# Attention stage: a new order of the work on a tile, and the sum of squares on VectorE

## The diff under test

In attention the order of the work of a tile is changed on all engines, and with it the order of the uses of the three shared banks: the second half of the scores stands directly behind q and k on TensorE, the late probabilities come behind them, the product for v ahead of their weighing, the turned q and k and g ahead of the output product. The scaling of the last two groups of probabilities moves one step later. `prob`, `top`, `sums` and `inv` have 12 places in place of 8 (groups 4 to 7 alternate by tile), and `v_pad` four in place of two. The norms are split: on POOL into the reciprocal deviation and the root mean square, on VectorE into `front` and `centre`; the sum of squares is one pass of VectorE in `centre` in place of a Square on ScalarE. The sums of the arithmetic are otherwise as they were. The diff, cut to its core:

```diff
     own_rows = m.sb("a_own_rows", [P, 2])
-    v_pad = m.sb("a_v", [P, 2, HEADS, 2 * HD])
+    v_pad = m.sb("a_v", [P, TT, HEADS, 2 * HD])
     mask = m.sb("a_mask", [P, P])
-    prob = m.sb("a_prob", [P, 8, 4, P])
-    top = m.sb("a_top", [P, 8, 4])
-    sums = m.sb("a_sums", [P, 8, 4])
-    inv = m.sb("a_inv", [P, 8, 4])
+    prob = m.sb("a_prob", [P, 12, 4, P])
+    top = m.sb("a_top", [P, 12, 4])
+    sums = m.sb("a_sums", [P, 12, 4])
+    inv = m.sb("a_inv", [P, 12, 4])
     probT = m.sb("a_probT", [P, 4, 4, P])
...
-    Q_K, LATE_PROBS, V, OUT, G, TURNED, EARLY_PROBS = 0, 2, 6, 7, 8, 9, 11
+    Q_K, LATE_PROBS, V, TURNED, G, OUT, EARLY_PROBS = 0, 2, 6, 7, 9, 10, 11
+
+    def place(t, n):
+
+        return n if n < 4 else n + 4 * (t % 2)
 
     def use_of(T, n):
 
...
@@ -1320,45 +1327,50 @@
             after(pool, F - 2, TURNED + which)
             nc.gpsimd.tensor_tensor(roped[:, which], rope_a[:, which], rope_b[:, which], ALU.add).then_inc(s["roped"], 1)
 
-        def scale(T, n):
-
+        def scale(T, t, n):
+
+            i = place(t, n)
             pool.wait_ge(s["inv_done"], T * 8 + n + 1)
-            nc.gpsimd.tensor_tensor(prob[:, n], prob[:, n],
-                                    inv[:, n].rearrange("p (a k) -> p a k", k=1).broadcast_to([P, 4, P]),
+            nc.gpsimd.tensor_tensor(prob[:, i], prob[:, i],
+                                    inv[:, i].rearrange("p (a k) -> p a k", k=1).broadcast_to([P, 4, P]),
                                     ALU.mult).then_inc(s["scaled"], 1)
 
-        norms(0)
-        norms(1)
+        rstd_of(0)
+        rms_of(0)
+        rstd_of(1)
+        rms_of(1)
         rope(0, 0)
         rope(0, 1)
-        norms(2)
+        rstd_of(2)
 
         def step(T, t, b, edge):
             if edge != 0:
-                scale(T - 1, 7)
-            for n in range(4):
-                scale(T, n)
+                scale(T - 1, t - 1, 6)
+                scale(T - 1, t - 1, 7)
+            scale(T, t, 0)
+            if edge is None or edge < TILES - 2:
+                rms_of(T + 2)
+            scale(T, t, 1)
             if edge != TILES - 1:
                 rope(T + 1, 0)
+            scale(T, t, 2)
+            if edge != TILES - 1:
                 rope(T + 1, 1)
-            for n in range(4, 7):
-                scale(T, n)
+            scale(T, t, 3)
+            scale(T, t, 4)
             if edge is None or edge < TILES - 3:
-                norms(T + 3)
+                rstd_of(T + 3)
+            scale(T, t, 5)
 
         over_tiles(pool, step)
-        scale(TILES - 1, 7)
+        scale(TILES - 1, TT - 1, 6)
+        scale(TILES - 1, TT - 1, 7)
 
     @block.scalar
     def _(act):
         act.wait_ge(s["const_set"], 2)
         act.wait_ge(s["const_in"], 16 * 6)
 
-        def sum_squares(F, tf):
-            act.wait_ge(s["h_done"], F + 1)
-            at_least(act, s["ms_done"], F)
-            nc.scalar.activation(square[:], h[:, tf], ACT.Square, accum_out=ssq[:]).then_inc(s["ssq_done"], 1)
-
         def g_high(F):
             reads(act, F - 2, G)
             nc.scalar.copy(g_hi[:], work_ps[G % 3][:]).then_inc(s["g_hi_done"], 1)
@@ -1370,11 +1382,11 @@
 
         def copy_v(F, tf):
             reads(act, F - 1, V)
-            at_least(act, s["pv_done"], (F - 1) * 4)
+            at_least(act, s["pv_done"], (F - 3) * 4)
             pairs = lambda ap: ap.rearrange("p (a two) e -> p a two e", two=2)
             v_bank = pairs(work_ps[V % 3][:].rearrange("p a n -> p (a n)").rearrange("p (h e) -> p h e", e=HD))
             for odd in range(2):
-                last = nc.scalar.copy(pairs(v_pad[:, tf % 2])[:, :, odd, odd * HD:(odd + 1) * HD], v_bank[:, :, odd])
+                last = nc.scalar.copy(pairs(v_pad[:, tf])[:, :, odd, odd * HD:(odd + 1) * HD], v_bank[:, :, odd])
             last.then_inc(free[V % 3], 1)
 
         def copy_q(F):
@@ -1388,11 +1400,12 @@
                 last = nc.scalar.mul(kT[:, odd], work_ps[(TURNED + 1) % 3][:], own_rows[:, odd:odd + 1])
             last.then_inc(free[(TURNED + 1) % 3], 1)
 
-        def exps(T, n):
+        def exps(T, t, n):
+            i = place(t, n)
             act.wait_ge(s["top_done"], T * 8 + n + 1)
             for k in range(4):
-                last = nc.scalar.activation(prob[:, n, k], prob[:, n, k], ACT.Exp, scale=-1.0, bias=top[:, n, k:k + 1],
-                                            accum_out=sums[:, n, k:k + 1])
+                last = nc.scalar.activation(prob[:, i, k], prob[:, i, k], ACT.Exp, scale=-1.0, bias=top[:, i, k:k + 1],
+                                            accum_out=sums[:, i, k:k + 1])
             last.then_inc(s["exp_done"], 1)
 
         def probs_turned(T, n):
@@ -1401,37 +1414,33 @@
             at_least(act, s["pv_done"], T * 4 + n // 4 * 2)
             nc.scalar.copy(probT[:, n % 4], work_ps[u % 3][:]).then_inc(free[u % 3], 1)
 
-        sum_squares(0, 0)
-        sum_squares(1, 1)
         g_high(0)
         copy_v(0, 0)
-        g_high(1)
         copy_q(0)
         copy_k(0)
-        sum_squares(2, 2)
+        g_high(1)
 
         def step(T, t, b, edge):
             for n in range(4):
-                exps(T, n)
+                exps(T, t, n)
             if edge != 0:
                 for n in range(4, 8):
                     probs_turned(T - 1, n)
-                ctx_high(T - 1)
-            exps(T, 4)
-            exps(T, 5)
+            exps(T, t, 4)
             if edge != TILES - 1:
                 copy_v(T + 1, (t + 1) % TT)
-            exps(T, 6)
-            if edge is None or edge < TILES - 2:
-                g_high(T + 2)
+            if edge != 0:
+                ctx_high(T - 1)
             if edge != TILES - 1:
                 copy_q(T + 1)
                 copy_k(T + 1)
+            exps(T, t, 5)
+            if edge is None or edge < TILES - 2:
+                g_high(T + 2)
             for n in range(4):
                 probs_turned(T, n)
-            exps(T, 7)
-            if edge is None or edge < TILES - 3:
-                sum_squares(T + 3, (t + 3) % TT)
+            exps(T, t, 6)
+            exps(T, t, 7)
 
         over_tiles(act, step)
         for n in range(4, 8):
...
@@ -1453,6 +1462,8 @@
             at_least(dve, s["centred"], F)
             hold(dve, s["pause"])
             nc.vector.bn_aggr(mv[:], stats[:]).then_inc(s["mv_done"], 1)
+
+        def centre(F, tf, b, par):
             dve.wait_ge(s["mv_done"], F + 1)
             dve.wait_ge(s["rep_in"], (b + 1) * 16)
             at_least(dve, s["r1_done"], F - 3)
@@ -1463,6 +1474,10 @@
             dve.wait_ge(s["rstd_done"], F + 1)
             nc.vector.scalar_tensor_tensor(out=h[:, tf], in0=h[:, tf], scalar=small[:, 1:2], in1=rep[:, par, 0],
                                            op0=ALU.mult, op1=ALU.add).then_inc(s["h_done"], 1)
+            dve.wait_ge(s["h_done"], F + 1)
+            at_least(dve, s["ms_done"], F)
+            nc.vector.scalar_tensor_tensor(out=square[:], in0=h[:, tf], scalar=1.0, in1=h[:, tf], op0=ALU.mult, op1=ALU.mult,
+                                           accum_out=ssq[:]).then_inc(s["ssq_done"], 1)
 
         def make_g(F, tf):
             dve.wait_ge(s["rms_done"], F + 1)
...
             dve.wait_ge(s["masked"], T * 8 + n + 1)
-            nc.vector.tensor_reduce(top[:, n], prob[:, n], AX.X, ALU.min).then_inc(s["top_done"], 1)
-
-        def masked(T, n):
+            nc.vector.tensor_reduce(top[:, i], prob[:, i], AX.X, ALU.min).then_inc(s["top_done"], 1)
+
+        def masked(T, t, n):
             dve.wait_ge(s["score_full"], T * 8 + n + 1)
-            if n % 4 == 0:
-                reads(dve, *use_of(T - 1, n + 3))
-                at_least(dve, s["exp_done"], (T - 1) * 8 + n + 4)
-            nc.vector.tensor_tensor(prob[:, n], mask[:].rearrange("p (a k) -> p a k", a=1).broadcast_to([P, 4, P]),
+            if n == 0:
+                reads(dve, *use_of(T - 1, 3))
+            if n == 4:
+                after(dve, *use_of(T - 2, 7))
+            nc.vector.tensor_tensor(prob[:, place(t, n)], mask[:].rearrange("p (a k) -> p a k", a=1).broadcast_to([P, 4, P]),
                                     score_ps[n % 4][:], ALU.subtract).then_inc(s["masked"], 1)
 
-        def invert(T, n):
+        def invert(T, t, n):
+            i = place(t, n)
             dve.wait_ge(s["exp_done"], T * 8 + n + 1)
-            nc.vector.reciprocal(inv[:, n], sums[:, n]).then_inc(s["inv_done"], 1)
+            nc.vector.reciprocal(inv[:, i], sums[:, i]).then_inc(s["inv_done"], 1)
 
         def finish(T, t):
             reads(dve, T + 1, OUT)
@@ -1520,62 +1538,70 @@
 
         dve.wait_ge(s["const_in"], 16 * 6)
         dve.wait_ge(s["const_set"], 2)
-        front(0, 0, 0, 0)
+        front(0, 0, 0)
+        centre(0, 0, 0, 0)
         make_g(0, 0)
-        front(1, 1, 0, 0)
+        front(1, 1, 0)
+        centre(1, 1, 0, 0)
         g_low(0)
         rope(0, 0, 0)
         rope(0, 0, 1)
         make_g(1, 1)
```

(128 more changed lines are left out.)

## What the kernel has to compute

```python
def _L1_attn_ref(x, attn_norm_w, ffn_norm_w, w_qkv, w_o, w_up, w_down):
    # HIDDEN 512, NUM_HEADS 32, HEAD_DIM 16, NUM_BLOCKS 4 (blocks of 128 tokens), EPS 1e-5
    residual = x
    h = _rmsnorm(x, attn_norm_w)
    qkv = jnp.einsum('bsh,oh->bso', h, w_qkv).reshape(B, S, 3, NUM_HEADS, HEAD_DIM)
    q, k, v = ...                                  # each (B, heads, S, 16)
    q = _apply_rope(q, cos, sin)
    k = _apply_rope(k, cos, sin)
    attn = jnp.einsum('bhqd,bhkd->bhqk', q, k) * scale
    invalid = causal_mask | block_mask             # causal inside each block of 128
    attn = jax.nn.softmax(jnp.where(invalid[None, None], mask_floor, attn), axis=-1)
    context = jnp.einsum('bhqk,bhkd->bhqd', attn, v).transpose(0, 2, 1, 3).reshape(B, S, HIDDEN)
    x = residual + jnp.einsum('bsh,oh->bso', context, w_o)
    ...                                            # the gated part, a later stage of the kernel
```

## Baseline

| | before |
|---|---|
| median of 3 runs | 3293.71 us (3284.45 to 3293.91) |
| profiled execution, its own time | 3297.55 us |
| span of the profiled execution | 3295.7 us |
| mean granted TensorE clock, of full speed | 0.913 |
| attention's products of probabilities and values, first to last start | 1316.8 to 2062.2 us |
| 1250 to 2062 us: TensorE busy | 704.49 us of 812 |
| same: VectorE, ScalarE, POOL busy | 614.81, 657.97, 420.23 us |
| same: granted TensorE clock | 0.97 |
| clearing of `a_v` on POOL, once | 1805 ns |

### Its profile

How to read it: one execution, slowest core, us unless ns; L and a number is a source line. 1 busy time by engine, 2 the same in 40 slices (tenths; PEclk the granted TensorE clock), 3 DMA queues, 4 the chain that set the end, 5 groups by cost and what they waited for, 6 DMA issues and landing times. The chain is left out here.

```text
span 3295.7 us, 58534 instructions
## 1 busy us (share of the span) xinstructions
PE 2676.7 (81%) x18400; PEld 2174.1 (66%) x18401; DVE 2087.4 (63%) x3414; ACT 1645.5 (50%) x4223; POOL 1522.0 (46%) x1421
## 2 busy tenths in 40 slices
PE   5388887888858824999989998499999998099776
PEld 1277776777855623777767776388888887088654
DVE  2388898898965465888878886244444444344377
ACT  0488877888743202888878888211111111233210
POOL 0289999899975522555545554111122122200043
PEclk9599999999988956999999999799999998599989
DMA  3212221222223212111111110311222221645476
GB/s 155 61 52 79 83 81 56 65 78 72 71 87 108 78 64 64 46 59 40 59 47 46 59 40 18 120 49 55 74 74 74 74 74 59 235 151 165 151 210 201
DMA packets 139919, 283.15 MB, mean 86 GB/s; under 512 B 19504, under 2 KB 21040, under 8 KB 138480
## 3 DMA queue, kind: packets, MB, share of 16 engines
q1 hardware_dynamic: 129408, 246.16, 23.0%
q0 software_dynamic: 10240, 33.56, 3.2%
HBM read 189.03 MB, written 90.64 MB: 85 GB/s over the span
## 5 line engine op out<-in xcount | busy, mean ns | idle before, releaser
L345 POOL TENSOR_TENSOR state_out<-state,c_row 128x512 f32<-128x512 f32 x512 | 656.3, 1312 | 68.5 <-DVE state L516 43.8
L516 DVE TENSOR_TENSOR_SCAN state<-decay,drive_ps 128x512 f32<-128x512 f32 x512 | 599.6, 1204 | 90.9 <-PE drive_ps L643 66.6
L1394 ACT ACTIVATE a_prob<-a_prob,a_top 128x128 f32<-128x128 f32 x1024 | 398.0, 395 | 52.9 <-DVE a_top L1499 52.9
L430 ACT ACTIVATE decay<-delta,a_neg 128x512 f32<-128x512 f32 x512 | 355.0, 714 | 79.5 <-DVE state L516 79.0
L1326 POOL TENSOR_TENSOR a_prob<-a_prob,a_inv 128x512 f32<-128x512 f32 x256 | 276.5, 1095 | 241.4 <-DVE a_inv L1511 240.6
L654 PE MATMUL y_ps<-ssm_ident,state_out 128*128 128x128 f32 x2048 | 318.2, 282 | 50.5 <-POOL state_out L345 40.4
L654 PEld LDWEIGHTS y_ps<-ssm_ident,state_out 128*128 128x128 f32 x2048 | 237.1, 144 | 110.0 <-POOL state_out L345 90.3
L424 ACT ACTIVATE u_times_b<-delta_xT,bT 128x512 f32<-128x512 f32 x320 | 227.8, 712 | 6.0 <-PE drive_ps L645 6.0
L645 PE MATMUL drive_ps<-ssm_ident,u_times_b 128*128 128x128 f32 x1280 | 202.4, 284 | 25.0 <-ACT u_times_b L424 13.3
L2439 POOL DMA_INDIRECT m_x<-scratch_sorted_y,m_slots x64 | 70.6, 1103 | 329.4 <-DVE m_slots L2562 319.0
L1966 ACT CAST f_a_hi<-f_turned 128x512 fp32r<-128x512 f32 x64 | 34.5, 589 | 376.7 <-PE f_turned L2179 376.7
(11 more groups left out here) (333 smaller groups left out, 6783.3 us busy)
## 6 DMA issues: line engine op xcount, KB each, us to landing
c_row<-scratch_c_rows SPq DMA_DIRECT2D x128, 256.0 KB, 3.2
m_x<-scratch_sorted_h SPq DMA_DIRECT2D x72, 256.0 KB, 2.7
scratch_sorted_y<-m_y SPq DMA_DIRECT2D x72, 256.0 KB, 2.1
wmod_sb<-in_L_wmod SPq DMA_DIRECT2D x2, 6144.0 KB, 25.2
x_in<-in_x_rows SPq DMA_DIRECT2D x8, 1024.0 KB, 6.2
x_res<-in_x_rows SPq DMA_DIRECT2D x8, 1024.0 KB, 6.3
scratch_x<-x_res SPq DMA_DIRECT2D x8, 1024.0 KB, 5.5
b_x<-scratch_x SPq DMA_DIRECT2D x8, 1024.0 KB, 7.3
```

Source lines behind the costliest of these rows:

```text
L345: nc.gpsimd.tensor_tensor(out_n[:, i % RING], state[:, i % RING], c_row[:, n % 4], ALU.mult).then_inc(s["out_done"], 1)
L430: nc.scalar.activation(decay[:, i % RING], delta[:, par, j], ACT.Exp, scale=a_neg[:, j, n:n + 1]).then_inc(s["decay_done"], 1)
L516: nc.vector.tensor_tensor_scan(state[:, slot], decay[:, slot], drive_ps[bank_of(i)][:], 0.0, ALU.mult, ALU.add).then_inc(s["scan_done"], 1)
L1394: last = nc.scalar.activation(prob[:, n, k], prob[:, n, k], ACT.Exp, scale=-1.0, bias=top[:, n, k:k + 1], accum_out=sums[:, n, k:k + 1])
```

## A guess before measuring

TensorE was taken to set the attention stage's pace (91.29 of 100 us busy). A tile falling from 23.46 to 22.75 us saves 0.7 us times 31 tiles, 22 us: 3294 - 22 = 3272 us, range 3236 to 3298.

## On the chip

New time over old: 0.996, so close to no change.

| | before | after |
|---|---|---|
| median of 16 runs each | 3291.18 us (3282.8 to 3298.01) | 3278.38 us (3268.51 to 3283.76) |
| ratio to before, 95% interval | | 0.996 (0.9953 to 0.9967) |
| profiled execution, its own time / span | 3297.55 / 3295.7 us | 3276.5 / 3274.7 us |
| mean granted TensorE clock | 0.913 | 0.915 |
| first to last product of probabilities and values | 1316.8 to 2062.2 us | 1309.7 to 2042.3 us |

The kernel is 0.4% faster, about 13 us. The stretch from the first to the last product of probabilities and values says the same: 745.4 us before, 732.6 after, 12.8 less over 31 tiles, or 0.41 us a tile. The tiles shown here differ by only 0.29 us: that of the kernel before is one of its shorter ones, as in the middle of the stage its tiles take 23.7 to 24.2 us.

The account below looks back on a forecast made before the run.

Parts of the forecast that it names:

- The late transposes: Late probabilities on TensorE: 3.62 us against 2.11 for the early ones, waiting for VectorE's rope; 1.5 us a tile to win.
- The new wait on g's bank: Second early transpose on TensorE: waits for VectorE's front (about 2.1 us) and finish; estimated 2 us in place of 0.37.
- a walk that gave 22.6 to 23.1: Stepping through one attention tile in the new order: 22.6 to 23.1 us, taken as 22.75 against 23.46 before.
- the 0.7, around the turned q and k and g: Attention tile: a further 0.7 us or so lost around the turned q and k and the low part of g.
- The wait for ctx: VectorE: the low part of ctx now follows value product and weighing, an estimated 1.2 us of new idle time.
- Its 2.4 us for all of TensorE's waits: Best case in the attention tile: all of TensorE's waits, 2.4 us, removed, making the kernel 75 us less.
- the 3219: Kernel time in us, about, were all of TensorE's 2.4 us of waits in attention removed.
- The sum of squares: VectorE in attention: adds about 0.75 us a tile, while the 0.83 us wait for POOL goes behind other work.
- VectorE's sum: VectorE's own work in an attention tile: about 20.8 us, with the ctx wait about 22.
- The way to slower: g's bank freed 1.2 us later, its high part following one more exponentials block: tile 23.95, kernel about 3309 us; slower 0.15.
- The doubled clearing of v: Clearing of v, doubled by the change: costs at most some 2 us, once.

## Looking back

### Why the prediction was right, and where it was off

The prediction said 3272 us, 3236 to 3298, faster; measured were 3278.4 us, 12.8 less than the 3291.2 of the kernel before, where 22 less than 3294 had been forecast. Which waits of TensorE go and which comes was right; the size of the gain was not.

**The late transposes.** These turn the probabilities of the second half of the heads. The prediction said that they wait 1.5 us a tile for VectorE's rope and that the second scores, put ahead of them, would end that. Right: from their start to the next work it was 3.62 us and is 2.03, and VectorE's wait of 1.39 us for the second scores is gone.

**The new wait on g's bank.** g is the scaled norm of a later tile; TensorE turns it in one of the three shared banks, and VectorE frees the bank when it has made the low part of g. The prediction said that the second early transpose would stand about 2 us for that. Right: 1.72 us, against a wait of 0.37 before the early transposes. This is the main cause of the small gain: the order frees TensorE's late transposes and hands most of it back at the early ones. With the late weighing put ahead of the product for v, g's low part ahead of the finish, and the high parts on ScalarE moved with them, that wait is gone and the kernel takes 3263.0 us, 15 less. The first edit alone gives 3294.1, since the finish and g's low part behind it then wait for the output product; the second alone, with g's low part ahead of the front too, gives 3275.6, since TensorE then waits 1.49 us for the bank that the finish frees.

**The size of the gain.** This is where the prediction was off: it took 22.75 us for a tile from a walk that gave 22.6 to 23.1, and the tile is 23.17, beyond the upper end. Its own terms for TensorE do not carry that figure: 1.5 and 0.7 us won (the 0.7, around the turned q and k and g, contains the 0.37 of g's wait) against 2 lost leave 0.2 us a tile, even if all of the 0.7 is won, and not 0.7. In the tiles shown the late transposes give 1.59 us and the turned q, k and g 0.59, the early transposes take 1.64, and the products with weights take 0.25 more, for which the forecast had no term: 0.29 us in all. It had none either for the last late transposes, which wait 0.27 us for ScalarE's copy, a wait that the 1.59 us are already less by. The wait for ctx, the weighted values, was put at 1.2 us of idle VectorE and was 1.87, and VectorE waits a further 0.21 for the second of the products q and k. How far the walk had each of these wrong is not known, since its steps are not given. Its 2.4 us for all of TensorE's waits, from which the 3219 comes, is also more than the 2.2 that it names, and than the 2.04 that TensorE's idle 8.71% makes of a tile.

**Luck.** Part of the nearness of the time is luck. The tile of 23.46 us from which the forecast counted is one of the shorter ones. Over the stage the median tile fell from 23.71 to 23.22 us, and the mean by 0.41 us. With 0.29 us a tile the gain would have been about 9 us (an estimate, 31 tiles), and not 12.8.

**The sum of squares.** It was booked as about 0.75 us more for VectorE, against a wait of 0.83 us that would go. Its length was right (0.69 us) and the wait went, but the booking missed what it does for ScalarE. In the new order ScalarE runs without a gap from its copies of the early transposes to those of the late ones and holds up TensorE's last late transposes by some 0.27 us, and the 0.63 us of its Square would stand in that run: with the sum put back on ScalarE the kernel took 3295.1 us, nothing gained by the order at all, and TensorE waited 0.73 us for a copy. On VectorE the sum is free there: cut to one column it gave 3276.4 us, within the noise of 3278.4. In the old order the same pass made the kernel 29 us slower (3322.8), 0.73 us in each ordinary tile, since TensorE's wait for the rope behind it grew from 0.42 to 1.15 us. So neither part of the change gains alone, and the 13 us are those of the pair.

**VectorE's sum.** Put at 20.8 us a tile; from one mask to the next it is 23.17 less 1.87 and 0.21 of waits, about 21.1. The forecast did not have that two passes would run slower where they now stand, in the mean of 32: the one that makes g 1.27 us against 0.78, the centring 1.13 against 0.75, while the one that adds into x2 fell from 1.04 to 0.72. The first has the wait for ctx behind it, and the second stands in the run from which a pass could be cut for nothing, so little of the missing time should be theirs. That was argued and not tried.

**The way to slower,** through g's high part coming late on ScalarE, did not occur: VectorE reached g's low part 1.4 us after the high part was done.

**The doubled clearing of v,** put at some 2 us at most, took 3.51 us in place of 1.81, once.

### What to carry to other kernels

Where several engines hand a few shared banks round, follow the loop through each bank's release, not one engine's waits: a reorder that removes a wait shows its gain only if the release that comes next in the loop is early too, and of two edits one can be worth 3 us and the other cost 16, and both together be worth 15. Before work goes to another engine, look whether that engine has a gap at that place; the same pass of 0.7 us cost 29 us in one order and nothing in the other. And in the walk through a tile, a few tenths on the loop are the whole answer: here the forecast tile and the measured one lie 0.42 us apart, and the whole gain is 0.41 us a tile.

### What the hardware showed that was not expected

In these traces a VectorE pass with two operands in SBUF and a POOL instruction that meet run one behind the other. The pass that makes g, in the changed kernel, and the mask behind it:

```profile
1886.58 1.27 DVE L1485 SCALAR_TENSOR_TENSOR a_g<-a_h,a_small,a_nw 128x512 f32<-128x512 f32 x1
1887.78 0.68 DVE L1523 TENSOR_TENSOR a_prob<-a_mask,a_score 128x512 f32<-128x512 f32 x1
```

POOL beside them:

```profile
1886.00 1.30 POOL L1328 TENSOR_TENSOR a_roped<-a_rope_a,a_rope_b 128x512 f32<-128x512 f32 x1
1887.25 1.50 POOL L1334 TENSOR_TENSOR a_prob<-a_prob,a_inv 128x512 f32<-128x512 f32 x1
```

The VectorE pass takes 0.75 us when nothing of POOL overlaps it. Here it begins within POOL's rope and ends 0.55 us after it, and POOL's next scaling, which begins within the VectorE pass, takes 1.50 us in place of its usual 1.04. It is so throughout the stage: of the 32 passes that make g, the 31 that begin within a POOL instruction take 1.17 to 1.75 us and the other 0.75; the pass that adds into x2 begins ahead of POOL's scaling and keeps its 0.72 us, and the scaling is the one that grows. The 58 scalings that begin within such a pass take 1.46 to 1.51 us, all others about 1.04. The masks, whose second operand lies in PSUM, keep their 0.68 us beside POOL's work.

The Trainium skill, "SBUF — State Buffer", section "SBUF: two separate sides", says that VectorE with two SBUF inputs and a GpSimd instruction that reads SBUF take a shared pair of ports in turn, for a whole instruction each. These rows agree with it, but for 0.2 us: begun only when POOL's rope had ended, a pass of 0.75 us would have ended 0.2 us later than it did.
